# A recurrent layer with a ternary projection: two steps' input sums built in PSUM, projections two steps later, weight preparation in six parts

### What does this kernel compute?

```python
def cell(h, x):                      # 32 steps, one after the other; x is [32, 32, 256]
    i_r, i_z, i_n = split(x @ W_ih + b_ih)
    h_r, h_z, h_n = split(h @ W_hh + b_hh)
    r = sigmoid(i_r + h_r)
    z = sigmoid(i_z + h_z)
    n = tanh(i_n + r * h_n)
    return (1.0 - z) * n + z * h
scale = mean(abs(weight))            # the projection of every h
w_t = clip(round(weight / (scale + 1e-10)), -1.0, 1.0)
w = weight + (w_t * scale - weight)
out = x + hs @ w.T + bias            # all float32, width 256, batch 32
```

### What was edited?

The sums of steps 0 and 1 are built in PSUM: the biases are spread there by small matmuls, ScalarE seeds step 1's bank once, and the input products of r and z of these steps go straight onto the sums, the first weight halves of both steps ahead of the second halves. The state is loaded ahead of the biases, the first inputs in two parts, the z weights by halves on two queues. Projections and their seeds move two steps on within a group; the last full group's projection starts its bank itself and gets its bias from an addition on VectorE in step 28. The weight preparation is cut into six parts. TensorE peels four steps, and its code is aligned to a slot.

```diff
+PEELED = GROUP
+ROUNDS = (T - PEELED) // RING
-            load_x(0, 0)
+            load_first_x(0, s_x[0])
             sp.dma_start(wi[:, 0]...)
             sp.dma_start(wh[:, 0]...)
-            sp.wait_ge(s_wi[0], 16)
+            sp.dma_start(wh_z[:, 0]...).then_inc(s_wz[0], 16)
+            load_first_x(1, s_xb)
             sp.dma_start(wt[:, :, :], w_out).then_inc(s_wo, 16)
...
+            act.dma_start(h_init[:, :], h0).then_inc(s_h0, 16)
             act.dma_start(bias_row[:, :], ...)
-            act.dma_start(h_init[:, :], h0).then_inc(s_h0, 16)
...
-                elif s % GROUP == 2 and not known_below(t, GROUP):
-                    act.wait_ge(s_y, 2 * rounds + s // GROUP)
+                elif peeled(t, T - 2):
+                    act.wait_ge(s_y, LAST)
+                    seed_y()
+                elif s % GROUP == 1 and not known_below(t, 2 * GROUP) and not peeled(t, T - 3):
+                    act.wait_ge(s_y, 2 * rounds + s // GROUP - 1)
                     seed_y()
-            act.wait_ge(s_flags, 6)
-            act.wait_ge(s_inputs, 1)
-            seed(0)
+            act.wait_ge(s_flags, 4)
+            act.wait_ge(s_gbias, 2)
+            act.activation(ps_sums[1], gate_bias[:, 1:, :], ACT.Copy).then_inc(s_seed, 1)
...
+            def direct_product(t, parts):
+                for c in parts:
+                    if t == 0:
+                        pe.wait_ge(s_wi[c], 16)
+                    x = x_in[:, t, c, :]
+                    tiles(ps_r[t], x, wi[:, c], BW, 2 * BW)
+                    tiles(ps_z[t], x, wi[:, c], 2 * BW, 3 * BW)
+                    done = tiles(input_bank(t)[:, 0:BW], x, wi[:, c], 0, BW, start=t > 0 and c == 0, stop=c == 1)
+                    if c == HALVES - 1:
+                        done.then_inc(s_gi, 1)
...
-                elif s % GROUP < HALVES and not known_below(t, GROUP):
-                    c = s % GROUP
+                elif peeled(t, T - GROUP, T - GROUP + 1):
+                    c = t - (T - GROUP)
+                    if c == 0:
+                        pe.wait_ge(s_y, LAST - 1)
+                    done = project((LAST - 1) % 2, c, start=c == 0)
...
+                elif s % GROUP >= GROUP - HALVES and not known_below(t, GROUP) and not peeled(t, T - 2):
+                    c = s % GROUP - (GROUP - HALVES)
...
+            pe.addr_align(FETCH, offset=FIRST_SLOT, max_nops=0)      # 256, 96
             pe.wait_ge(s_const, 1)
-            for i, gates in enumerate(ps_gates):
-                for k in range(GATES):
-                    if (i, k) != BIAS_BANK:
-                        set_flags(gates[:, k, :])
+            set_flags(ps_gates[0][:, GATES - 1, :])
+            set_flags(ps_gates[1][:, GATES - 1, :])
+            set_flags(ps_r[1])
+            set_flags(ps_z[1])
             pe.wait_ge(s_const, 2)
             pe.wait_ge(s_bias, 16)
-            spread_biases()
-            for _ in range(WARM):
-                keep_warm()
-            input_product(0, 0, 0)
-            pe.wait_ge(s_spread, 1)
-            set_flags(ps_gates[BIAS_BANK[0]][:, BIAS_BANK[1], :])
-            input_product(1, 1, 0)
-            for t in range(FLAG_STEP + 1):
+            for side in (0, GATES):
+                spread(ps_r[0], side + 1, start=side == 0)
+                spread(ps_z[0], side + 2, start=side == 0)
+            spread(ps_n[0], GATES).then_inc(s_biasp, 1)
+            spread(ps_in[:, 0:BW], 0, start=True).then_inc(s_biasp, 1)
+            keep_warm()
+            pe.wait_ge(s_gbias, 2)
+            pe.wait_ge(s_x[0], 16)
+            direct_product(0, (0,))
+            pe.wait_ge(s_seed, 1)
+            direct_product(1, (0,))
+            direct_product(0, (1,))
+            direct_product(1, (1,))
+            for t in range(PEELED):
                 step(t, t, 0)
...
-                if peeled(t, *range(PREPARE, PREPARE + 2 + HALVES)):
+                if peeled(t, *range(PREPARE, RING)):
                     prepare_w_out(t - PREPARE)
+                if peeled(t, T - GROUP):
...
+                    dve.tensor_tensor(x_res[:, (LAST - 1) % 2, :], x_res[:, (LAST - 1) % 2, :], out_bias[:, :],
+                                      ALU.add).then_inc(s_res_bias, 1)
...
             def prepare_w_out(part):        # the parts after the change, each an operation of 256 columns
...
+                    is_above(0)                 # part 0, behind the three small ones
+                    is_above(1); ternary(0)     # part 1
+                    ternary(1)                  # part 2
+                    delta(0)                    # part 3
+                    total(0)                    # part 4
+                    delta(1); total(1)          # part 5
```

More of the change, by code:

```diff
@@ L48 @@
 FLAG_STEP = 2
+W_READY = 9, 11
 SIDES = 3
 PREPARE = 2
-ROUNDS = (T - FLAG_STEP - 1) // RING
+PEELED = GROUP
+ROUNDS = (T - PEELED) // RING
 BIASES = 2 * GATES * BW
-WARM = 1
-BIAS_BANK = 1, 1
+DIRECT = 2
+FETCH, FIRST_SLOT = 256, 96
 def gru_projection_kernel(nc, xT, x_rows, h0, w_ih, w_hh, w_hz, gate_biases, w_out, b_out, y_rows):
@@ L92, in gru_projection_kernel @@
         bias_row = ctx.enter_context(nc.sbuf_tensor("bias_row", [1, BLOCKS * BIASES], F32))
-        biases = sb("biases", [P, 2, GATES, BW])
-        gate_bias = sb("gate_bias", [P, GATES, BW])
+        gate_bias = sb("gate_bias", [P, GATES + 1, BW])
         inputs = sb("inputs", [P, 2, GATES + 1, BW, 2])
@@ L113, in gru_projection_kernel @@
         ps_r, ps_z, ps_n = ([g[:, k, :] for g in ps_sums] for k in range(GATES))
-        ps_biases = ps_all[BIAS_BANK[0]][:, BIAS_BANK[1], 2 * BW:]
         ps_in = pb("ps_in")[:, 0:GATES * BW]
@@ L122, in gru_projection_kernel @@
         s_wh = [sem(f"s_wh{c}") for c in range(HALVES)]
-        s_wz = sem("s_wz")
+        s_wz = [sem(f"s_wz{c}") for c in range(HALVES)]
         s_wo = sem("s_wo")
@@ L127, in gru_projection_kernel @@
         s_biasp = sem("s_biasp")
-        s_spread = sem("s_spread")
         s_obias = sem("s_obias")
@@ L134, in gru_projection_kernel @@
         s_const = sem("s_const")
+        s_res_bias = sem("s_res_bias")
         s_flags = sem("s_flags")
         s_gbias = sem("s_gbias")
+        s_xb = sem("s_xb")
         s_gi = sem("s_gi")
@@ L182, in store, with load_first_x @@
                 sp.dma_start(y_rows[bass.ds(g * P, P), :], y[:, slot, :]).then_inc(s_stored, 16)
-            load_x(0, 0)
+            def load_first_x(part, signal):
+                steps = slice(part * GROUP // 2, (part + 1) * GROUP // 2)
+                sp.dma_start(x_in[:, steps, :, :].rearrange("p t c b -> p (t c b)"),
+                             xT[:, part * GROUP // 2 * BW:(part + 1) * GROUP // 2 * BW]).then_inc(signal, 16)
+            load_first_x(0, s_x[0])
             sp.dma_start(wi[:, 0].rearrange("p j n -> p (j n)"), w_ih[:, 0, :]).then_inc(s_wi[0], 16)
             sp.dma_start(wh[:, 0].rearrange("p j n -> p (j n)"), w_hh[:, 0, :]).then_inc(s_wh[0], 16)
-            sp.wait_ge(s_wi[0], 16)
+            sp.dma_start(wh_z[:, 0].rearrange("p j n -> p (j n)"), w_hz[:, 0, :]).then_inc(s_wz[0], 16)
+            load_first_x(1, s_xb)
             sp.dma_start(wt[:, :, :], w_out).then_inc(s_wo, 16)
@@ L223, in _ @@
         def _(act):
+            act.dma_start(h_init[:, :], h0).then_inc(s_h0, 16)
             act.dma_start(bias_row[:, :], gate_biases.rearrange("j a n -> a (j n)")).then_inc(s_bias, 16)
-            act.dma_start(h_init[:, :], h0).then_inc(s_h0, 16)
             act.dma_start(wi[:, 1].rearrange("p j n -> p (j n)"), w_ih[:, 1, :]).then_inc(s_wi[1], 16)
             act.dma_start(wh[:, 1].rearrange("p j n -> p (j n)"), w_hh[:, 1, :]).then_inc(s_wh[1], 16)
-            act.dma_start(wh_z[:, :].rearrange("p c j n -> p c (j n)"), w_hz).then_inc(s_wz, 16)
+            act.dma_start(wh_z[:, 1].rearrange("p j n -> p (j n)"), w_hz[:, 1, :]).then_inc(s_wz[1], 16)
             act.wait_ge(s_const, 1)
@@ L249, in step @@
                                    ACT.Tanh).then_inc(s_addends[c], 1)
-                if not peeled(t, T - 1):
+                if not (known_below(t, DIRECT - 1) or peeled(t, T - 1)):
                     act.wait_ge(s_inputs, t + 2)
-                    if not known_below(t, 1):
-                        act.wait_ge(s_u, t)
+                    act.wait_ge(s_u, t)
                     seed(s + 1)
@@ L261, in step @@
                     act.wait_ge(s_obias, 16)
-                    act.wait_ge(s_flags, 7)
+                    act.wait_ge(s_flags, 5)
                     seed_y()
-                elif s % GROUP == 2 and not known_below(t, GROUP):
-                    act.wait_ge(s_y, 2 * rounds + s // GROUP)
+                elif peeled(t, T - 2):
+                    act.wait_ge(s_y, LAST)
                     seed_y()
-            act.wait_ge(s_flags, 6)
-            act.wait_ge(s_inputs, 1)
-            seed(0)
+                elif s % GROUP == 1 and not known_below(t, 2 * GROUP) and not peeled(t, T - 3):
```

(113 more changed lines are left out.)

### What did one profiled run look like?

One profiled execution on the slowest core, in us unless ns is written; L12 is line 12 of the kernel. 1 busy time (PEld: TensorE's weight loads), 2 busy tenths in 40 slices (PEclk: granted clock), 3 DMA queues, 4 the chain that ended last, 5 costly groups with the idle time before them and its releaser, 6 DMA issues.

```text
span 81.6 us, 5188 instructions
## 1 busy us (share of the span) xinstructions
PE 67.6 (83%) x2130; PEld 44.9 (55%) x2130; DVE 61.2 (75%) x319; ACT 38.0 (47%) x172; POOL 0.2 (0%) x4
## 2 busy tenths in 40 slices
PE   4999978978997799679977997799878997797640
PEld 4722656656565466456555664566556655565510
DVE  2043187999997789888898889788988797779760
ACT  0420175555456445644465556555564446444600
POOL 0000000000000000000000000000000000000000
PEclk9999999999999999999999999999999999999999
DMA  0899300400025000500051005000422001100202
GB/s 23 205 384 402 97 8 0 137 0 12 0 77 155 5 8 11 183 8 0 0 160 37 0 0 164 29 0 0 124 74 59 0 13 66 57 0 8 68 2 63
DMA packets 4986, 5.38 MB, mean 66 GB/s; under 512 B 1037, under 2 KB 4205, under 8 KB 4974
## 3 DMA queue, kind: packets, MB, share of 16 engines
q1 hardware_dynamic: 4396, 4.26, 17.2%
q10 hardware_dynamic: 578, 0.96, 3.2%
HBM read 4.17 MB, written 1.05 MB: 64 GB/s over the span
## 4 chain that ended last, share of the span: by engine, by line
PE 45%; DVE 35%; DMA 7%; ACT 5%; issue 3%; ACTq 1%
PE ps_gates L284 23%; DVE n_pre L435 11%; PE ps_in L284 11%; PE ps_y L321 9%; DVE states L449 9%; DMA wi<-w_ih 7%; DVE addends L442 6%; ACT inputs L243 5%; DVE hT L452 4%; PE ps_y L284 2%; DVE inputs L417 2%; DVE wt L482 1%; DVE w_delta L479 1%; DVE w_ternary L474 1%; PE ps_gates L334 1%
## 5 line engine op out<-in xcount | busy, mean ns | idle before, releaser
L284 PE MATMUL ps_gates<-wh,hT 128*32 128x64 f32 x992 | 21.3, 224 | 9.6 <-DVE hT L452 9.2
L284 PEld LDWEIGHTS ps_gates<-wh,hT 128*32 128x32 f32 x992 | 16.1, 109 | 20.5 <-DVE hT L452 17.8
L284 PE MATMUL ps_in<-wi,x_in 128*32 128x192 f32 x496 | 26.7, 332 | 0.1
L435 DVE TENSOR_TENSOR_SCAN n_pre<-ps_gates,inputs 128x64 f32<-128x64 f32 x64 | 15.1, 277 | 9.5 <-ACT inputs L243 8.3
L243 ACT ACTIVATE inputs<-ps_gates 128x64 f32<-128x64 f32 x32 | 7.4, 233 | 24.8 <-PE ps_gates L284 24.8
L284 PEld LDWEIGHTS ps_in<-wi,x_in 128*32 128x32 f32 x496 | 13.7, 111 | 3.4 <-DMA wi<-w_ih 0.8
L449 DVE TENSOR_TENSOR_SCAN states<-factors,addends 128x64 f32<-128x64 f32 x64 | 15.2, 279 | 0.0
L248 ACT ACTIVATE addends<-n_pre 128x32 f32<-128x32 f32 x64 | 13.3, 233 | 0.6 <-DVE n_pre L435 0.4
L236 ACT ACTIVATE ps_gates<-inputs 128x192 f32<-128x192 f32 x32 | 10.8, 337 | 4.2 <-PE ps_gates L334 4.2
L284 PE MATMUL ps_gates<-wh_z,hT 128*32 128x64 f32 x496 | 12.6, 219 | 0.0
L417 DVE TENSOR_TENSOR inputs<-ps_in,gate_bias 128x192 f32<-128x192 f32 x31 | 10.6, 341 | 1.4 <-PE ps_in L284 1.4
(11 more groups left out here) (45 smaller groups left out, 21.0 us busy)
## 6 DMA issues: line engine op xcount, KB each, us to landing
x_in<-xT SPq DMA_DIRECT2D x8, 128.0 KB, 2.5
x_res<-x_rows SPq DMA_DIRECT2D x8, 128.0 KB, 2.3
y_rows<-y SPq DMA_DIRECT2D x7, 128.0 KB
wi<-w_ih SPq DMA_DIRECT2D x1, 384.0 KB, 3.8
wi<-w_ih ACTq DMA_DIRECT2D x1, 384.0 KB, 5.4
wh<-w_hh SPq DMA_DIRECT2D x1, 256.0 KB, 5.2
wh<-w_hh ACTq DMA_DIRECT2D x1, 256.0 KB, 5.4
wh_z<-w_hz ACTq DMA_DIRECT2D x1, 256.0 KB, 5.6
```

The lines of the kernel that those rows point to most:

```text
L284: done = pe.matmul(bank[j * B:(j + 1) * B, :], stationary, w[:, j, c0:c1], start=start, stop=stop, tile_position=(0, j * B), skip_group_ch ...
L435: dve.tensor_tensor_scan(n_pre[:, half, :].rearrange("p e k -> p (e k)"), ps_gates[s % 2][:, GATES - 1, c * BW:(c + 1) * BW], inputs[:, s ...
```

### What were the times without the change?

| what | |
|---|---|
| time, median of 3 runs | 84.14 us (83.44 to 84.2) |
| time of the profiled execution | 83.53 us |
| its span | 81.6 us |
| busy share, PE / DVE / ACT | 83% / 75% / 47% |
| chain that ended last, PE / DVE / DMA / ACT | 45% / 35% / 7% / 5% |
| second half of the input weights, issue to landing | 1.71 to 7.15 us |

### Did it help?

The edit cost 2.9% of the run time.

The changed kernel is slower: 86.5 us (median of 4 runs, 85.71 to 86.83) against 84.08 us, ratio 1.029 with a 95% interval of 1.020 to 1.038. The profiled execution took 85.71 us with a span of 83.5 us, against 83.53 us and 81.6 us. Ratios here leave out runs more than 1.5% above the fastest of the same kernel; where a kernel's runs scatter by more, the median of all of them stands beside the ratio.

A forecast was written before the change was run, and what follows sets the result against it. It took TensorE's products after the second weight half landed to bound the time ahead of step 0, and VectorE steps 2 to 5. Sum: 84.1 - 1.0 (prologue) - 0.3 (weight preparation) = 82.8 us, range 81.8 to 83.9.

The forecast's parts named there:

- The prologue: Ahead of step 0: 0.9 to 1.9 us replace 3.03 us before the first hidden product; 1.0 us gain taken.
- pass through to the end: From step 0 to the kernel's end: the prologue's 1.0 us gain was subtracted in full from 84.1 us.
- Weight preparation: VectorE in the early steps: about 0.6 us lost there, of which smaller pieces fitting its idle time give back about 0.3.
- The moved projections: Projections moved within a group: the same work in the same gaps, counted as 0.
- the extra addition: Addition in step 28: costs 0 to 0.1 us.
- The placing of the code: Position of TensorE's code: left at 0, plus or minus 0.3 us.
- The strongest way to the slower side: TensorE at half pace, first hidden product still at 10.2 us, each loop stalled by code place: 84.9 us; slower given 0.08.

### Why was the prediction wrong?

The prediction was 82.8 us, faster; the time was 86.5 us, slower, and outside its range. The main cause is that TensorE runs out of code: it reaches the end of the instructions that have been brought to it before the next have come. In steps 0 to 10 it stops where a border of 256 instructions falls, 1.79 us in step 0 and 0.27 to 0.91 us in steps 6, 8 and 10, 3.6 us in all in the profile, while the next 16 KB of its instructions are on their way. The kernel before has none of these stops among TensorE's waits. That it is the code and its place, and not the work, is shown by moving the code alone: with the alignment taken out the changed kernel took 84.32 us, with its first instruction at slot 224 of a block of 256 it took 89.03 us, at slot 96, as changed, 86.5 us, and the stops of the profiled runs went along, 1.3, 6.2 and 3.6 us.

Point by point:

- The prologue was forecast to gain 1.0 us, out of a possible 1.1 to 2.1. The first hidden product starts 1.77 us earlier, 8.22 for 9.99 us. The mechanism was right and its size too small. (The biases are spread by 24 small products, not 20, which matters little.)
- It was taken to pass through to the end, and it did not. Some 315 instead of some 114 TensorE instructions now stand ahead of step 0. In the kernel before, the first border is crossed in step 0, at about 10.6 us, and from there TensorE takes 4.1 to 4.5 us from one border to the next. If a piece is usable 1.4 us after its transfer's end there too, it came about 0.6 us ahead of need at five of six borders and just in time at the sixth: an estimate, from the ends of the transfers and with the borders where the unaligned changed kernel has them. In the changed one the first border is crossed among the input products at about 6.2 us and the second reached in step 0, 3.1 us later, at 9.4 us; the piece behind it starts to arrive at 8.66 us and is usable at 11.2. Nor does the gain pass through without the alignment: step 0 then starts at 8.24 us, but steps 0 to 11 take 28.29 us for 26.07, by stops of 1.3 us and, in part, a slower TensorE in step 0 (1.08 us for 0.69 in the hidden product of r and n). With step 0 held back by 1.35 us the time was 86.34 us, about as without (ratio 1.035 for 1.029, overlapping intervals), though the profiled run was 0.96 us longer.
- Weight preparation was to give back 0.3 us. Steps 3 to 5 now take 2.07 to 2.12 us each, where steps 2 to 5 had taken 2.17 to 2.31. From the start of step 2 to that of step 6 it is 8.74 us for 9.05, a gain of 0.31 us with a pause of 0.12 us in it: right. But the slower steps had also given the code time to arrive, since two steps are about one piece.
- The moved projections were counted as 0 and the extra addition as 0 to 0.1 us: steps 12 to the end take 42.30 us for 42.24. Right.
- The placing of the code was "0, plus or minus 0.3". This is the step that failed. It was left as a remainder although the diff had an alignment in it, and the alignment cost 2.2 us by the medians, about 1.7 by the ratios, against the changed kernel without it (ratio 1.029 for 1.009). What the alignment does not explain, 1.009 instead of a gain, is the failure of the pass-through above.
- The strongest way to the slower side named stalls at the new place, but together with a TensorE at half pace and a start no earlier, and its 84.9 us was too low. Of these the stalls came, in the first pass through the code and not in each loop; TensorE came to full pace at about 8.2 us (four tiles of 64 columns took 0.21 us before that and 0.11 after).

Without the alignment the change still comes out at 1.009 times the kernel before, with 1.3 us of stops left; taking these off its profiled run of 84.31 us gives 83.0 us, near the forecast. That is arithmetic and not a run. Putting back a wait that spreads the weight loads took the time to 85.25 us and the stops to 2.4 us, so the crowded loads are at most a smaller part: the ratio of 1.018 (1.012 to 1.025) overlaps that of the changed kernel. What stays open is what delays the start of a transfer, when TensorE comes up to pace, and whether any place lets the change beat the kernel before reliably: at slot 16 ten runs went from 81.93 to 85.06 us with a median of 84.07, above the 83.34 of the kernel before.

The Trainium skill, "Runtime: NRT & Kernel Launch", section "Instruction fetch mechanics", says that code is refilled in blocks of 256 instructions, the next fetched while the current one runs, and that crossing into the next is "mostly hidden". By that rule the place would cost next to nothing. The trace agrees on the 256 instructions and the 16 KB; it does not on the cost, which was up to 1.79 us at one border.

### What carries over to other kernels?

A faster prologue is worth only what the engine can then execute: if TensorE issues many small instructions, count them up to each border of 256 and compare the time it takes with the 3.5 to 6.3 us that the next piece took to come here. When a trace shows "issue" in the middle of a run of like tiles, look at the instruction queue's transfers before looking for a dependence. An alignment of the code is a change of its own: take it out and measure, since place alone moved this kernel's median between 84.1 and 89.0 us. And before a difference between two profiled runs is put down to the change, compare how long like products took in the same step: here TensorE's pace in step 0 differed between runs too.

### What did the runs show of the hardware?

- A piece of TensorE's code is 16 KB. Its transfer took 0.9 to 1.7 us, and where TensorE stopped it went on 1.2 to 1.5 us after its end. In the first pass it started 1.1 to 4.0 us after the border ahead had been passed in the changed kernel and its variants, 1.0 to 1.3 us in the kernel before. No row shows what it waits for in that time; it was long also where the DMA queues were nearly idle.
- Two plain steps, 4.2 us, are about 264 instructions. Where TensorE stopped, it was 3.5 to 6.3 us from one border to the next usable piece; the transfer is about as slow as the steps, so a lead once lost is not won back before the loop repeats. In later rounds no piece is brought: in the changed kernel q8 has no packet between 38 and 72 us.
- TensorE came up to its full pace at different times in runs whose first products are the same: the hidden product for r and n of step 0 took 0.62 us in the changed kernel and 1.08 us without its alignment. Full pace can be lost again: at slot 16 the granted clock was 0.50 (1.2 GHz) from 18.7 to 22.0 us, after a stop of 1.3 us, some work and a wait; after the stop of 1.79 us in the changed kernel it stayed at full.
- Every kernel has one further small pause on VectorE, between the two transposes that end step 13 (0.20 us at 42.0 us in the changed kernel, 0.10 us at 40.2 us before, and after no other step), and q8 brings nothing then. Step 14 begins with a drawn-out product for it (0.84 us at 40.28 us before, for 0.69); the pause is not explained.
